# Three banks of attention scores as one ring over the whole run, with the batch loops of TensorE and ScalarE written out

## The edit

The table of banks, which gave tiles 0 to 14 of a head group bank n mod 3 and tile 15 bank 1, goes. The tiles are numbered through the whole run, and each takes bank (16 i + n) mod 3, where i counts head groups. Since the bank now depends on i, the loops over batches of TensorE and of ScalarE are written out.

```diff
-        RING, BR, BS2, BPV = 4, 0, 4, 7
+        RING, BR, BS2, S2_BANKS, BPV = 4, 0, 4, 3, 7
...
-        S2_BANK = [n % 3 for n in range(GH * TB - 1)] + [1]
-
-        def s2_before(n):
-
-            m = n - 1
-            while S2_BANK[m % (GH * TB)] != S2_BANK[n]:
-                m -= 1
-            return m
+        def s2_bank(i, n):
+
+            return BS2 + (GH * TB * i + n) % S2_BANKS
...
-                        act.activation(probs[:, GH * (t % 2) + j, :], ps[:, BS2 + S2_BANK[n], :],
+                        act.activation(probs[:, GH * (t % 2) + j, :], ps[:, s2_bank(i, n), :],
                                        ACT.Exp, scale=SCALE).then_inc(s_exp, 1)
 
-            for i in range(NG):
+            for i in range(NG * B):
                 exps(i)
 
-            def batch_exps(b):
-                for g in range(NG):
-                    exps(NG * b + g)
-
-            loop(act, 1, B, batch_exps)
...
-                            pe.wait_ge(s_exp, 4 + GH * TB * i + s2_before(n) + 1)
-                            pe.matmul(ps[:, BS2 + S2_BANK[n], :], k_st[0:SR + 2, g, j, P * t:P * t + P],
+                            pe.wait_ge(s_exp, 4 + GH * TB * i + n + 1 - S2_BANKS)
+                            pe.matmul(ps[:, s2_bank(i, n), :], k_st[0:SR + 2, g, j, P * t:P * t + P],
                                       q_st[0:SR + 2, g, j, :], start=True, stop=True).then_inc(s_s2, 1)
...
-            steps(0)
-            loop(pe, 1, B - 1, steps)
+            for b in range(B - 1):
+                steps(b)
```

## The program it belongs to

```python
x = x + _L0_xattn_ref(_layernorm(x, axis=-1), ctx_1024, ctx_1024, L0_xattn_Wq, L0_xattn_bq, L0_xattn_Wo, L0_xattn_bo)
x = x + _L0_ffn_ref(_layernorm(x, axis=-1), ...)

# in the attention, NUM_HEADS = 16, D_K = 16
scores = jnp.einsum('bhsd,bhtd->bhst', qh, kh) / math.sqrt(D_K)
attn = jax.nn.softmax(scores, axis=-1)
out = jnp.einsum('bhst,bhtd->bhsd', attn, vh)
```

## The kernel as it stood

| what | value |
|---|---|
| time, median of 3 runs | 547.92 us (547.01 to 549.63) |
| the profiled execution's own time | 550.58 us |
| its span | 548.8 us, 9501 instructions |
| busy over the span: PE, DVE, ACT, POOL | 494.9, 378.8, 243.3, 132.3 us |
| busy from 110 to 165 us (55 us): PE, DVE, ACT | 54.08, 50.15, 35.85 us |
| granted TensorE clock: mean; 55 to 110 us; 110 to 275 us | 0.969; 0.91; 1.00 of full |
| DMA queues for instructions (q8 and q14) | 26 packets, 0.31 MB, 0.2% and 0.1% of 16 engines' span |

### Its profile

How to read it: one execution, slowest core, us unless ns; L and a number is a source line. 1 busy time by engine, 2 the same in 40 slices (tenths; PEclk the granted TensorE clock), 3 DMA queues, 4 the chain that set the end, 5 groups by cost and what they waited for, 6 DMA issues and landing times. The chain is left out here.

```text
span 548.8 us, 9501 instructions
## 1 busy us (share of the span) xinstructions
PE 494.9 (90%) x2297; PEld 261.4 (48%) x2298; DVE 378.8 (69%) x950; ACT 243.3 (44%) x504; POOL 132.3 (24%) x153
## 2 busy tenths in 40 slices
PE   3999689999999999999999999899999999999920
PEld 2445222223322332232554755567777777777710
DVE  6856699899899989986549583156556655665517
ACT  2576557666566656667433322223332333233300
POOL 5365312421010100100000577202222222222210
PEclk9999789999999999999999999899999999999975
DMA  8789623343223222300029984112222222222139
GB/s 264 196 243 222 233 76 68 90 96 86 62 75 69 68 67 68 70 1 2 0 92 367 297 283 156 59 39 58 58 74 61 58 58 75 60 58 58 59 119 359
DMA packets 45932, 61.78 MB, mean 113 GB/s; under 512 B 9353, under 2 KB 39026, under 8 KB 45906
## 3 DMA queue, kind: packets, MB, share of 16 engines
q1 hardware_dynamic: 42498, 52.09, 35.1%
q0 software_dynamic: 3408, 9.38, 4.5%
HBM read 41.56 MB, written 19.76 MB: 112 GB/s over the span
## 5 line engine op out<-in xcount | busy, mean ns | idle before, releaser
L958 DVE TENSOR_REDUCE nmax<-ps 128x1 f32<-128x512 f32 x256 | 161.5, 673 | 18.7 <-PE ps L1404 18.3
L761 ACT ACTIVATE arena<-ps 128x512 f32<-128x512 f32 x256 | 135.4, 600 | 75.4 <-PE ps L1504 74.3
L1622 PE MATMUL ps<-arena,work 128*128 x312 | 105.3, 461 | 0.0
L1504 PE MATMUL ps<-arena 114*128 114x512 bf16 x256 | 96.4, 386 | 3.9 <-ACT arena L761 2.8
L1404 PE MATMUL ps<-arena 112*128 112x512 bf16 x256 | 97.8, 392 | 2.3 <-DVE nmax L958 2.3
L677 POOL DMA_INDIRECT results<-work,token x39 | 37.4, 959 | 143.6 <-DVE work L1305 143.6
L1428 PE MATMUL ps<-arena 128*32 128x512 f32 x512 | 68.2, 604 | 1.0 <-DVE tA L980 1.0
L1622 PEld LDWEIGHTS ps<-arena,work 128*128 128x128 f32 x312 | 54.7, 190 | 20.9 <-issue 2.5
L1504 PEld LDWEIGHTS ps<-arena 114*128 114x128 bf16 x256 | 24.8, 98 | 81.2 <-ACT arena L761 49.1
L1639 PE MATMUL ps<-arena,work 128*128 (+1 forms) x234 | 57.1, 379 | 0.7 <-ACT work L839 0.7
L832 ACT ACTIVATE work<-work 128x352 f32<-128x352 f32 x39 | 19.4, 497 | 73.6 <-DVE work L1288 73.6
(11 more groups left out here) (157 smaller groups left out, 561.7 us busy)
## 6 DMA issues: line engine op xcount, KB each, us to landing
arena<-q_parts SPq DMA_DIRECT2D x32, 192.0 KB, 3.9
arena<-k_parts SPq DMA_DIRECT2D x32, 192.0 KB, 4.1
arena<-in_L_ffn_w SPq DMA_DIRECT2D x16, 352.0 KB
work<-slot_rows SPq DMA_DIRECT2D x39, 130.0 KB, 2.3
arena<-results SPq DMA_DIRECT2D x8, 512.0 KB, 8.0
arena<-in_L_ffn_b SPq DMA_DIRECT2D x2, 1408.0 KB
xres<-in_x SPq DMA_DIRECT2D x4, 512.0 KB, 6.9
work<-in_ctx SPq DMA_DIRECT2D x4, 512.0 KB, 6.4
```

The lines of the kernel that those rows point to most:

```text
L761: act.activation(probs[:, GH * (t % 2) + j, :], ps[:, BS2 + S2_BANK[n], :], ACT.Exp, scale=SCALE).then_inc(s_exp, 1)
L958: dve.tensor_reduce(nmax[:, par, u:u + 1], ps[:, BR + bank, :], AX_X, ALU.max, negate=True).then_inc(s_rc, 1)
L1504: pe.matmul(ps[:, BS2 + S2_BANK[n], :], k_st[0:SR + 2, g, j, P * t:P * t + P], q_st[0:SR + 2, g, j, :], start=True, stop=True).then_inc(s_ ...
L1622: ins = pe.matmul(ps[:, 1 + 2 * par + half, 0:F], xbT[:, par, k, :], w13_sb[:, ex, k, F * half:F * half + F], start=(k == 0), stop=(k == K ...
```

## Forecast, written ahead of the run

TensorE was taken to pace the attention, VectorE close behind, ScalarE pacing batch 3's last two groups. Gains of 1.0 (batch 0), 1.0 (batches 1 and 2) and 1.1 us (batch 3) sum to 3.1: 545.0 us, 543.3 to 547.6.

## Timing with the edit

New time over old: 0.9962, so close to no change.

The change makes the kernel slightly faster: 547.27 us (median of 18 runs, 545.61 to 550.56) against 549.52 us for the kernel before (median of 18 runs, 547.01 to 551.61). The ratio is 0.9962, with a 95% interval of 0.9944 to 0.9979, so between 1.2 and 3.1 us are saved, 2.1 us by the middle. The three runs of before that stood ahead of the prediction lay low: 547.92 us times the ratio is 545.8 us.

A forecast was written before the change was run, and what follows sets the result against it.

The forecast's parts named there:

- The step of 3.10 us falls to 2.85: Last attention step of a head group: tile 15's weights wait 0.24 us for ScalarE; the change removes about 0.25 us.
- One reading beside it: Score tiles of a head group: all except tile 15 were said to come three tiles after their bank's predecessor.
- Batches 1 and 2 gain in their first two groups alone, because VectorE sets the others; 1.0 us: Attention, batches 1 and 2: third and fourth groups also wait for VectorE, mostly swallowing their gain; two groups each remain, 1.0 us.
- Writing out the loops costs and brings nothing: Batch loops: put at nothing, as the step into the loop's first batch takes 3.10 us like a last step elsewhere.
- The last two groups give 0.3 us each: Batch 3's last two head groups, where ScalarE paces: an estimated gain of 0.3 us for each.
- All four groups of batch 0 give 1.0 us: Attention, batch 0: about 0.25 us saved per head group reaches the end in all four, 1.0 us.
- What follows shifts with the attention: After the attention: what follows starts when that ends and shifts with it; a little may be given back there.
- A gain of over half a per cent: Whole kernel: faster by over 0.5% was given 0.52, within 0.5% 0.42, slower 0.06.
- The feared fetching of longer streams: Batches 1 and 2: one instruction wait in each of eight groups costs 8 us, giving 553 us; slower had chance 0.06.

## Afterwards

### Why the prediction was right in its cause and off in its sum

The main cause of the measured outcome is the bank of the last score tile of each head group. A head group has 16 score tiles, made by TensorE four to a step and exponentiated by ScalarE, and they pass through three PSUM banks. The last tile reused the bank of the tile two before it, waited for that tile's exponential, and held TensorE up for 0.25 us. With the banks taken in turn through a batch, and the loops as they were, the kernel took 0.9960 (0.9931 to 0.9989) of the time before, as with the whole change (0.9962, 0.9944 to 0.9979). With such a tile in every step it took 1.0179 (1.0139 to 1.0220). What the prediction had wrong is the price of writing out the loops: it put that at nothing, and by the traces it took back some 0.6 us of the gain.

- **The step of 3.10 us falls to 2.85.** Right: the last step of batch 0 took 2.85 us (119.00 to 121.85), and the last tile's matmul came 0.44 us after the one before it, not 0.68. One reading beside it was wrong without harm: the second tile of the next group also came only two tiles after its predecessor, and not three. That cost nothing; in batch 1 its weights started 0.23 us behind the first tile's, before and after.
- **Batches 1 and 2 gain in their first two groups alone, because VectorE sets the others; 1.0 us.** Right in kind: the third and fourth groups of batch 1 took 12.43 and 12.95 us before, 12.43 and 12.96 after. The two batches gained 0.87 us, as the second group gave 0.19 and not 0.25; the missing 0.06 belongs to the next point.
- **Writing out the loops costs and brings nothing.** This step failed. It was read off the step from batch 0 into the loop, 3.10 us, taken to be like a last step elsewhere; but in the trace before, a last step inside batch 0, where exponentials were already written out, took 3.17 us (105.58 to 108.75). With the loops alone written out and the banks as before, the kernel was 0.34% slower (0.07% to 0.61%), 1.9 us by the middle, of which the trace puts 0.9 down to later starts. Written out, ScalarE's first exponential of a step carries two waits, and the one that ends last was given an instruction of its own ahead of it, which delays the start by 0.06 us. TensorE hides that where it sets the pace and no tile waits for the bank of the tile two before it: the first group of batch 1 took 11.65 us with ScalarE's two waits in either order. Where ScalarE sets the pace, in the last two head groups, a step took 2.46 us in place of 2.40, and with the two waits in the other order 2.39 again: 8 x 0.06 us. The same on TensorE, ahead of the output projection in the second groups of batches 1 and 2, took 2 x 0.06 us.
- **The last two groups give 0.3 us each.** About right as a sum, by luck, as two errors went against each other: the last tile gave 0.49 us in each, and the later exponentials took about as much as one of them back over eight steps. The two together gained 0.50 us of the 0.6.
- **All four groups of batch 0 give 1.0 us.** Too large here: in the traces they gave 0.77. The second to the fourth gained 0.31 each (11.96 to 11.65), more than 0.25, as the late exponential had made the wait longer. The first one took longer, 12.89 us in place of 12.71: TensorE's clock stood at half for 4.9 us of it (until 78.4), and before for 2.4 (until 74.0). With ScalarE's waits swapped, and with the ring alone and the loops kept, the first group took 12.39, so the 0.18 is put down to the clock in this execution and not to the change.
- **What follows shifts with the attention.** Not decided by one pair of traces, where the part behind the attention differs by 2.5 us. The measured 2.1 us (1.2 to 3.1) agree with the 2.65 us by which the attention got shorter in the traces, and neither show nor rule out that something is given back.

So 3.1 us were forecast, the traces show 2.65 in the attention, and the measured times 2.1. A gain of over half a per cent was called the likeliest by a little; 0.38% was measured, below that bound. The feared fetching of longer streams did not come: 28 instruction packets in place of 26, and the groups of batches 1 and 2 no longer than before.

The Trainium skill's "Perfetto Trace Analysis", section "Identifying Dependency Chains", says that an instruction that waits on several engines may have an EventSemaphore instruction with the further wait put ahead of it. This case's trace agrees, here for two semaphores that TensorE alone counts up, and prices it: 62 ns where the wait that ends last is the one put ahead. Its section "Optimization Strategy" says that the same gap again and again on an engine that should be full can mean too few buffers. Here the gap of 0.24 us at the end of a head group that TensorE paces went with the order of the same three banks, and no bank was added.

### What to carry to other kernels

When a ring of buffers restarts with each group, and the group's length is no multiple of the ring, look at the tile at the seam: it may wait on a nearer predecessor than all others, and one stretch of the timeline with the distance counted shows its price. Price such a wait by the engine that paces each stretch: here it was 0.25 us where TensorE paced, 0.49 where ScalarE did, and nothing where VectorE was behind. And where an instruction has two waits, see which of them is put into an instruction ahead of it: that should be the one that is over early. Here the order in which the two were written decided it.

### What the runs showed of the hardware that was not expected

TensorE's clock fell to half for stretches of some microseconds at other places in each trace, though the matmuls are the same. Busy times of each engine by stretch; behind PE, PEld, DVE, ACT and POOL come the granted clock, DMA share and GB/s. Before:

```profile
72.00:78.00 6.00, 5.42 (x25) 1.84 (x24) 6.00 (x13) 4.34 (x8) 0.00 (x0) 0.83 0.10 32
350.00:354.00 4.00, 3.18 (x9) 2.67 (x10) 0.00 (x0) 0.99 (x2) 0.00 (x0) 0.57 0.14 41
```

After:

```profile
72.00:78.00 6.00, 5.95 (x13) 1.73 (x13) 6.00 (x12) 2.60 (x5) 0.29 (x1) 0.50 0.39 131
350.00:354.00 4.00, 4.00 (x21) 3.51 (x20) 0.69 (x1) 0.38 (x1) 0.00 (x0) 1.00 0.00 0
```

At 1.0 the clock is 2.4 GHz and at 0.5 it is 1.2. In the first stretch after got half the clock throughout, before 0.83 of it; in the second, among the experts, before had 0.57 and after the full clock. With the loops written out alone it was at 0.50 from 268 to 270 us, in a step that took 6.93 us in place of 5.59:

```profile
268.00:270.00 2.00, 2.00 (x8) 1.08 (x7) 1.38 (x2) 0.43 (x1) 0.00 (x0) 0.50 0.00 0
```

The time of a run goes with its granted clock: among the 18 runs of after the fastest, 545.61 us, had 0.973 of full clock as its mean, and the slowest, 550.56, had 0.963. With runs of the kernel before between 547.01 and 551.61 us, a change of 2 us is seen in the medians of many runs and in the length of single steps, and not in the spans of one pair of traces.
